# Steps 2 to 5 of each scan chunk 512 columns wide, the gated product in nine pieces between them

### Which function is being tuned?

```python
xr, gate = split(x @ W_in.T); xr = xr + t_emb
xn = layernorm(silu(causal_conv4(xr) + b_conv)) * ln_g + ln_b      # 512 channels
Bm, Cm, dt = split(xn @ W_xproj.T)                                 # 16 states each
Ad = 1 + tanh(dt @ W_dt.T + b_dt) * 0.01 * -tanh(A_log)
Bd = Bm * minimum(norm(xn), 1)
def step(h, (ad, bd, xt, ct)):                                     # h: 16 states x 512 channels
    h = clip(h * ad[:, :, None] + bd[:, :, None] * xt[:, None, :], -10, 10)
    return h, einsum('bd,bdh->bh', ct, h)
out = x + ((y + D * xn) * silu(gate)) @ W_out.T
```

### What was edited?

Steps 2 to 5 of every chunk but the first are done with one sum and one clip of 512 columns each. They count on `s_pre[1]` and `s_h[1]` alone, so the counts of half 0 are worked out anew (`first_halves`). The gated product is cut into nine pieces of 56 or 57 columns: one ahead of step 2, and one behind each of the eight wide instructions. On TensorE `turn_y` and `project_out` stand later in the window, and one part of the convolution earlier; on ScalarE the order of the chunk's instructions is another. In the diff, `steps` is cut to its new order.

```diff
@@ -30,6 +30,8 @@
 MT, KT = DI // 128, DM // 128
 CLIP = 10.0
 DIRECT = 4
+WIDE = range(2, 6)
+PIECES = 2 * len(WIDE) + 1
 COPIED = T - DIRECT
 MAIN = range(2, 14)
 WIDTHS = {"tap": TAPS * MT, "cond": MT * NB, "gain": MT, "beta": MT, "dcol": MT, "alog": 1, "bdt": 1, "round0": 1,
@@ -547,7 +549,7 @@
                 for q in range(4):
                     for e in range(2):
                         if q == 3 or e == 1:
-                            pe.wait_ge(s_h[e], num(i, k, T, 13 + q))
+                            pe.wait_ge(s_h[e], num(i, k, T, 13 + q) - (0 if e else len(WIDE) * (NCH - 1)))
                         else:
                             pe.wait_ge(s_h[1], num(i, k, T, 13 + q))
                         mm = pe.matmul((py[1], pc)[e][32 * q:32 * q + 32, 0:256],
@@ -579,23 +581,22 @@
                 skip(i, k)
                 if c + 2 < NCH:
                     conv(i, k + 2, 0)
-                if c >= 1:
-                    turn_y(i, k - 1)
+                    conv(i, k + 2, 1)
                 if c + 1 < NCH:
                     turn_back(i, k + 1, pv[0])
                     token_coef(i, k + 1)
-                if c + 2 < NCH:
-                    conv(i, k + 2, 1)
                 y_group(i, k, 0)
                 if c + 2 < NCH:
                     conv(i, k + 2, 2)
                 if c >= 1:
-                    project_out(i, k - 1)
+                    turn_y(i, k - 1)
                 if c + 2 < NCH:
                     conv(i, k + 2, 3)
                 if c + 1 < NCH:
                     row_coef(i, k + 1)
                 y_group(i, k, 1)
+                if c >= 1:
+                    project_out(i, k - 1)
                 gate(i, k, min(3, NCH - c))
                 if c == NCH - 1:
                     filler(pv[1], 2)
@@ -668,8 +669,18 @@
 
         @block.vector
         def _(dve):
+            def wide(i, k, s):
+
+                return 2 * i + k >= 1 and s in WIDE
+
+            def first_halves(i, k, s):
+
+                c = 2 * i + k
+                return T * c + s - len(WIDE) * max(c - 1, 0) - (len([q for q in WIDE if q < s]) if c >= 1 else 0)
+
             def scan_pre(i, k, s, e):
-                half = slice(256 * e, 256 * e + 256)
+                columns = slice(0, 512) if wide(i, k, s) else slice(256 * e, 256 * e + 256)
+                before = wide(i, k, s - 1)
                 if s == 0 and e == 0:
                     dve.wait_ge(s_ad, num(i, k, 1, 1))
                     if from_chunk(i, k, 1):
@@ -679,39 +690,56 @@
                 if s == 1 and e == 0 and not from_chunk(i, k, 1):
                     dve.wait_ge(s_v0, 1)
                 if s >= 1 or from_chunk(i, k, 1):
-                    dve.wait_ge(s_h[e], num(i, k, T, s))
+                    if e == 0 and not before:
+                        dve.wait_ge(s_h[0], first_halves(i, k, s))
+                    if e == 1 or before or wide(i, k, s):
+                        dve.wait_ge(s_h[1], num(i, k, T, s))
                 if s >= DIRECT and e == 0:
                     dve.wait_ge(s_v, num(i, k, COPIED, s - DIRECT + 1))
                 direct = DIRECT if from_chunk(i, k, 1) else 2 * DIRECT
                 v = pv[s % DIRECT] if s < direct else xv[k % 2][:, s - DIRECT, :]
-                dve.scalar_tensor_tensor(out=pre[:, half], in0=h[:, (s - 1) % 8, half], scalar=ad[k % 2][:, s:s + 1],
-                                         in1=v[:, half], op0=ALU.mult, op1=ALU.add).then_inc(s_pre[e], 1)
+                done = s_pre[1] if wide(i, k, s) else s_pre[e]
+                dve.scalar_tensor_tensor(out=pre[:, columns], in0=h[:, (s - 1) % 8, columns], scalar=ad[k % 2][:, s:s + 1],
+                                         in1=v[:, columns], op0=ALU.mult, op1=ALU.add).then_inc(done, 1)
 
             def scan_clip(i, k, s, e):
-                half = slice(256 * e, 256 * e + 256)
-                dve.wait_ge(s_pre[e], num(i, k, T, s + 1))
+                columns = slice(0, 512) if wide(i, k, s) else slice(256 * e, 256 * e + 256)
+                if e == 0 and not wide(i, k, s):
+                    dve.wait_ge(s_pre[0], first_halves(i, k, s) + 1)
+                else:
+                    dve.wait_ge(s_pre[1], num(i, k, T, s + 1))
                 if e == 0 and s % 4 == 0 and (s >= 8 or from_chunk(i, k, 1)):
                     dve.wait_ge(s_yg, num(i, k, 4, s // 4 - 1))
-                dve.tensor_scalar(h[:, s % 8, half], pre[:, half], -CLIP, CLIP, ALU.max, ALU.min).then_inc(s_h[e], 1)
-
-            def gated(i, k):
-
-                dve.wait_ge(s_yg, num(i, k, 4, 4))
-                dve.wait_ge(s_sg, num(i, k, 1, 1))
-                if from_chunk(i, k, 1):
-                    dve.wait_ge(s_yt, num(i, k))
-                dve.tensor_tensor(yg[:, :], py[k % 2][:, :], sg[:, :], ALU.mult).then_inc(s_ygs, 1)
+                done = s_h[1] if wide(i, k, s) else s_h[e]
+                dve.tensor_scalar(h[:, s % 8, columns], pre[:, columns], -CLIP, CLIP, ALU.max, ALU.min).then_inc(done, 1)
+
+            def gated(i, k, piece):
+
+                part = slice(512 * piece // PIECES, 512 * (piece + 1) // PIECES)
+                if piece == 0:
+                    dve.wait_ge(s_yg, num(i, k, 4, 4))
+                    dve.wait_ge(s_sg, num(i, k, 1, 1))
+                    if from_chunk(i, k, 1):
+                        dve.wait_ge(s_yt, num(i, k))
+                made = dve.tensor_tensor(yg[:, part], py[k % 2][:, part], sg[:, part], ALU.mult)
+                if piece == PIECES - 1:
+                    made.then_inc(s_ygs, 1)
 
             def pair(i, fixed=None):
                 for k in range(2):
-                    c = 4 if fixed is None else 2 * fixed + k
                     for s in range(T):
-                        for e in range(2):
-                            scan_pre(i, k, s, e)
-                        for e in range(2):
-                            scan_clip(i, k, s, e)
-                        if s == 2 and c >= 1:
-                            gated(i, k - 1)
+                        if wide(i, k, s):
+                            if s == WIDE.start:
+                                gated(i, k - 1, 0)
+                            scan_pre(i, k, s, 0)
+                            gated(i, k - 1, 2 * (s - WIDE.start) + 1)
+                            scan_clip(i, k, s, 0)
+                            gated(i, k - 1, 2 * (s - WIDE.start) + 2)
+                        else:
+                            for e in range(2):
+                                scan_pre(i, k, s, e)
+                            for e in range(2):
+                                scan_clip(i, k, s, e)
 
 
             dve.memset(h[:, 7, :], 0.0).then_inc(s_zero, 1)
@@ act: steps(i, k, c), the new order (conditions on c left as they are) @@
+                scale_v(5); window(k + 2); xn_by_channel(k + 1); scale_v(6); scale_v(7); scale_v(8)
+                square(k + 1); scale_v(9); spread_tokens(k + 1); scale_v(10)
+                y_by_channel(k - 1); xn_by_token(k + 1); conv_silu(k + 2); scale_v(11)
+                step_size(k + 1); row_mean(k + 2); round_weights(k + 1); scale_v(12)
+                row_coef_out(k + 1); row_variance(k + 2); scale_v(13); output(k - 1)
+                scale_v(14); scale_v(15); gate_silu(k); normal(k + 2); scale_v(k + 1, 4)
```

More of the change, by code:

```diff
@@ L932, in steps @@
             def steps(i, k, c):
-                if c >= 1:
-                    scale_v(i, k, 5)
+                scale_v(i, k, 5)
                 if c + 2 < NCH:
@@ L938, in steps @@
                     xn_by_channel(i, k + 1, pv[0])
-                if c >= 1:
-                    scale_v(i, k, 6)
-                    scale_v(i, k, 7)
+                scale_v(i, k, 6)
+                scale_v(i, k, 7)
+                scale_v(i, k, 8)
                 if c + 1 < NCH:
                     square(i, k + 1, pv[0])
-                scale_v(i, k, 8)
+                scale_v(i, k, 9)
+                if c + 1 < NCH:
+                    spread_tokens(i, k + 1)
+                scale_v(i, k, 10)
                 if c >= 1:
@@ L947, in steps @@
                 if c + 1 < NCH:
-                    spread_tokens(i, k + 1)
-                scale_v(i, k, 9)
-                scale_v(i, k, 10)
+                    xn_by_token(i, k + 1, pv[0])
+                if c + 2 < NCH:
+                    conv_silu(i, k + 2)
                 scale_v(i, k, 11)
                 if c + 1 < NCH:
[L953 to L960, removed]
+                    step_size(i, k + 1)
                 if c + 2 < NCH:
@@ L963, in steps @@
                 if c + 1 < NCH:
-                    step_size(i, k + 1)
+                    round_weights(i, k + 1)
+                scale_v(i, k, 12)
+                if c + 1 < NCH:
                     row_coef_out(i, k + 1)
@@ L967, in steps @@
                     row_variance(i, k + 2)
-                if c + 1 < NCH:
-                    round_weights(i, k + 1)
+                scale_v(i, k, 13)
+                if c >= 1:
```

(6 more changed lines are left out.)

### Where does the old version spend its time?

The page is one execution under the profiler, slowest core; times in us unless marked ns, Lnnn a source line. Parts: engine busy times, 40 slices in busy tenths (PEclk is TensorE's granted clock), DMA queues, the critical chain, the costliest instruction groups (busy, mean ns, idle before and its releaser), DMA issues.

```text
span 663.1 us, 16699 instructions
## 1 busy us (share of the span) xinstructions
PE 632.5 (95%) x4475; PEld 425.1 (64%) x4475; DVE 645.4 (97%) x2119; ACT 541.6 (82%) x1373; POOL 126.9 (19%) x195
## 2 busy tenths in 40 slices
PE   9999999999999999999999999999999999999878
PEld 6766667666667666667666667666667666666533
DVE  6699999999999999999999999999999999999996
ACT  3598988888888888888888888888898888898662
POOL 0112211212211212220221220221221121221100
PEclk9999999999999999999999999999999999999689
DMA  5367667867667876667776667875666776665780
GB/s 149 120 178 216 175 182 203 227 177 191 179 174 214 214 196 180 182 173 204 214 203 188 178 174 192 214 229 176 173 178 181 212 229 186 175 185 161 203 221 16
DMA packets 74089, 123.00 MB, mean 185 GB/s; under 512 B 8336, under 2 KB 20904, under 8 KB 74040
## 3 DMA queue, kind: packets, MB, share of 16 engines
q1 hardware_dynamic: 74048, 122.57, 67.2%
HBM read 109.92 MB, written 12.58 MB: 185 GB/s over the span
## 4 chain that ended last, share of the span: by engine, by line
DVE 84%; issue 8%; PE 6%; ACT 1%; DVEq 0%; ACTq 0%
DVE pre L687 55%; DVE h L695 27%; DVE yg L703 3%; PE py L614 1%; PE pc L388 1%; PE pg L348 1%; PE pc L358 1%; PE pv L536 0%; PE py L501 0%; PE pv L570 0%; ACT xv L912 0%; PE pg L513 0%; PE pg L370 0%; PE py L553 0%; ACT xnT L854 0%
## 5 line engine op out<-in xcount | busy, mean ns | idle before, releaser
L687 DVE SCALAR_TENSOR_TENSOR pre<-h,ad,xv 128x256 f32<-128x256 f32 x760 | 331.0, 475 | 0.2
L912 ACT ACTIVATE xv<-xv,bc 128x512 f32<-128x512 f32 x380 | 269.4, 748 | 18.8 <-DMA xv<-xn_scratch 18.7
L695 DVE TENSOR_SCALAR h<-pre 128x256 f32<-128x256 f32 x1024 | 248.4, 283 | 0.0
L358 PEld LDWEIGHTS pc<-diag,xr 128*128 128x128 f32 x992 | 122.7, 192 | 26.9 <-issue 25.2
L358 PE MATMUL pc<-diag,xr 128*128 128x128 f32 x992 | 136.0, 280 | 0.1
L501 PE MATMUL py<-h,cw 128*32 128x512 f32 x992 | 133.0, 608 | 3.2 <-DVE h L695 3.2
L687 DVE SCALAR_TENSOR_TENSOR pre<-h,ad,pv 128x256 f32<-128x256 f32 x264 | 114.2, 473 | 2.9 <-PE pv L452 2.7
L1073 POOL TENSOR_SCALAR ad<-th,acol 128x16 f32<-128x16 f32 x32 | 33.5, 1046 | 204.2 <-ACT th L884 165.7
L348 PEld LDWEIGHTS pg<-xt,win 128*128 128x128 f32 x496 | 57.7, 191 | 22.8 <-issue 22.8
L348 PE MATMUL pg<-xt,win 128*128 128x128 f32 x496 | 63.5, 281 | 0.0
L513 PE MATMUL pg<-wgate,xtb 128*128 128x512 f32 x128 | 63.5, 618 | 0.0
(11 more groups left out here) (127 smaller groups left out, 742.1 us busy)
## 6 DMA issues: line engine op xcount, KB each, us to landing
xv<-xn_scratch SPq DMA_DIRECT2D x380, 256.0 KB, 4.5
xn_scratch<-xn SPq DMA_DIRECT2D x32, 256.0 KB, 2.0
xt<-in_xT SPq DMA_DIRECT2D x32, 128.0 KB, 3.7
xtb<-in_xT SPq DMA_DIRECT2D x32, 128.0 KB, 4.5
out<-fin SPq DMA_DIRECT2D x32, 128.0 KB, 4.2
win<-in_w_in SPq DMA_DIRECT2D x1, 512.0 KB, 3.7
wgate<-in_w_gate SPq DMA_DIRECT2D x1, 512.0 KB, 3.7
wout<-in_w_out SPq DMA_DIRECT2D x1, 512.0 KB, 4.8
```

What stands on the lines that cost most here:

```text
L358: pe.matmul(pc[:, 128 * m:128 * m + 128], xr[k % 2][:, m, 32 * n:32 * n + 128], diag[:, n, m, :], start=(n == 0 and m == 0), stop=False)
L687: dve.scalar_tensor_tensor(out=pre[:, half], in0=h[:, (s - 1) % 8, half], scalar=ad[k % 2][:, s:s + 1], in1=v[:, half], op0=ALU.mult, op1= ...
L695: dve.tensor_scalar(h[:, s % 8, half], pre[:, half], -CLIP, CLIP, ALU.max, ALU.min).then_inc(s_h[e], 1)
L912: act.activation(xv[j][:, n, :], xv[j][:, n, :], ACT.Copy, scale=bc[j][:, s:s + 1]).then_inc(s_v, 1)
```

### What were the times without the change?

| | |
|---|---|
| median of 3 runs | 665.4 us (665.11 to 665.87) |
| the profiled execution's own time | 665.08 us |
| its span in the profile | 663.1 us |
| VectorE (DVE) busy | 645.4 us, 97% |
| TensorE (PE) busy | 632.5 us, 95% |
| ScalarE (ACT) busy | 541.6 us, 82% |
| chain of waits that ended last | DVE 84%, issue 8%, PE 6%, ACT 1% |
| TensorE before `turn_y`, in the chunk at 301 us | 0.81 us idle, released by DVE yg |

### Faster or slower?

New time over old: 0.9945, so faster.

| | before | after |
|---|---|---|
| median of 5 runs each | 665.4 us (664.2 to 666.1) | 661.5 us (660.8 to 662.7) |
| ratio, 95% interval | | 0.9945 [0.9932, 0.9958] |
| the profiled execution's own time | 665.1 us | 661.1 us |
| its span | 663.1 us | 659.0 us |
| VectorE busy | 645.4 us | 639.7 us |

The change makes the kernel 3.9 us faster, 0.55%. In most chunks the distance between two products is the one in the table. Of the 30 distances before, four are 0.15 us longer and one 0.35; of those after, three are 0.11 to 0.16 us longer, and the last but one chunk takes 20.30 us, 0.76 more than the others.

What follows compares the result with a forecast made beforehand. VectorE was taken to set the time, busy 645.4 of 663.1 us. Saving 0.76 and adding 0.58 nets -0.18 us per chunk, counted as -0.15 x 31 = -4.6 us: 661.0 us, between 657.0 and 668.0.

Steps and rivals of the forecast that it cites:

- What the wide form saves: VectorE's sums and clips in four steps: joining two 256-column instructions saves 0.12 us per sum, 0.07 per clip, 0.76 per chunk.
- What the pieces cost: Gated product on VectorE: nine pieces of 57 columns take 1.19 us against 0.61 whole, adding 0.58 us per chunk.
- The late start of 0.17 us: Gated product on VectorE: it starts about 0.17 us late, after three waits, whether whole or in pieces.
- Whether the waits are covered: Between wide instructions on VectorE: slot plus piece, 0.79 us for the sum and 0.47 for the clip, just covers the wait.
- The allowance of up to 0.1 us for second waits: VectorE's steps that also read xv: second waits may expose some 0.05 us three times, taking back up to 0.1.
- The slower side: Wide dependent pairs on VectorE expose 0.1 us in eight places, 0.65 per chunk worse, about 675 us; chance of slower 0.25.
- the new order was taken to cost nothing: TensorE: the product's turn goes behind other work, which removes its wait for the product; no cost was counted.
- ScalarE's part: ScalarE must still have steps 11 to 13 of xv ready, with about a microsecond of room.

### Why the forecast held, and which of its steps missed

The forecast was 661.0 us, 4.6 us saved by -0.15 in each of 31 chunks. Measured were 661.5 and 3.9. The mechanism was right in the steady part of the kernel. A chunk there gained a little more than was counted, and the end of the kernel lost what was put at nothing, so that the size came out right partly by luck.

**The main cause.** VectorE sets the time in the steady part, and a chunk there fell from 19.72 to 19.54 us, -0.18, all on VectorE: with the new order of TensorE and ScalarE alone it stayed at 19.73. Step by step from the kernel before: the new order +1.6 us (666.9), nine pieces between plain steps +15.2 (682.1), the wide form -20.6 (661.5). The gain is the small difference of two large terms.

**What the wide form saves**, said to be 0.76 us per chunk, if sum and clip scale by columns as the product does: measured 0.69 by the chunks (20.23 with plain steps and pieces, 19.54 with wide ones). The sum scales like the product: two of 256 columns hold VectorE 0.78 to 0.80 us and one of 512 columns 0.65 to 0.67, so 0.13 is fixed and a column costs 1.03 ns. The clip does not: two hold it 0.40 us and a wide one 0.33, so a column costs 0.5 ns, but the fixed 0.07 is the one that was estimated. The 0.07 that are missing from 0.76 lie at the first piece: the wide sum behind it starts 0.19 us after it, not 0.12, as it still waits for the second of the two plain clips.

**What the pieces cost**, said to be 0.58 us per chunk (nine pieces at 1.19, less 0.61 for the product whole): measured 0.50. The product whole holds VectorE 0.60 us, and the nine pieces between plain steps take 1.10, 0.12 each where 0.13 was counted. The late start of 0.17 us was counted for both and cancels. Only one of the 31 products in the trace before has it, and it is the one that was read; the others start as soon as the two clips before them allow (0.40 us after the first clip's start):

```profile
324.19 0.49 DVE L695 TENSOR_SCALAR h<-pre 128x256 f32<-128x256 f32 x2
324.59 0.68 DVE L703 TENSOR_TENSOR yg<-py,sg 128x512 f32<-128x512 f32 x1
```

The Trainium skill (Vector Engine (DVE) Microarchitecture Reference, 5.2 Measured stream behaviour on trn2) gives 1.0417 ns per column plus about 75 ns per instruction for the built-in one- and two-source operations. The trace agrees for the pieces (an estimate from the page's figures is 0.134 us for 57 columns, measured 0.12 to 0.13). For the sum, which also reads a scalar per partition, the measured fixed part is 0.13 us, and for the clip the measured column is 0.5 ns; there the measurement decides.

**Whether the waits are covered.** Said: a dependent instruction starts 0.03 us after the end of the one before, and a piece just fills that. Both are shown: with the product whole and nothing between the wide instructions each starts 0.03 to 0.04 us after the other's end, a wide step takes 1.24 us, and with two pieces in it 1.25. Without the pieces between them the chunk is 20.01 us and the kernel takes 675.2. The allowance of up to 0.1 us for second waits on the steps that read `xv`, of which 0.03 was counted, was not paid: their wide steps take 1.25 and 1.24 us like the others.

**The slower side.** The strongest way to the other side was a wait of 0.1 us exposed at each of eight places, "0.65 us per chunk worse", with 675 us. That sum doesn't come out: 31 x 0.65 is 20 us, which makes about 681 us from the forecast or 686 from the kernel before. That the kernel with the product whole took 675.2 us is therefore no agreement with it.

The Trainium skill (VectorE: DVE Perf Modes, Rules for kernel authors) advises for chained VectorE operations to "Minimize op *count*, not sems". Here the form with eight fewer instructions per chunk was the slower one, 675.2 against 661.5 us, as the eight stood between dependent instructions; on the sums and clips alone, which the wide form halves, the rule and the runs agree.

**The step that failed: the new order was taken to cost nothing.** It was looked at in a steady window alone. There TensorE's wait for the product (0.81 us in one chunk) goes as said, and a wait of about 0.4 us for the recurrence before a sum of `y` comes in its place, without making VectorE wait. In the last chunk the order moves TensorE's projection behind the second group of `y`, next to the gate and the filler. With the order alone VectorE then waits 2.66 us for TensorE before the last product where it waited 0.61, and the kernel takes 666.9 us, 1.6 more than before; with the old order in this one window it takes 664.6 and waits 0.61 again. The granted clock has a part in it: in the kernel after it is 0.53 from 637 to 647 us, which is the lower of the two levels (1.2 GHz) for nearly all of the stretch, where before it is 0.83. Just before, TensorE had stood waiting for VectorE for 3.2, 1.35 and 1.3 us. These are the rows of that stretch and of the projection in it, each before and then after (window, us | TensorE, weight loads, VectorE, ScalarE, GpSimd busy | granted clock, DMA share, GB/s):

```profile
637.00:647.00 10.00, 7.36 (x48) 4.78 (x40) 10.00 (x34) 5.21 (x8) 0.00 (x0) 0.83 0.91 228
644.97 2.34 PE L536 MATMUL pv<-wout,ygT 128*128 128x256 f32 x8
```

```profile
637.00:647.00 10.00, 7.93 (x34) 5.37 (x35) 10.00 (x35) 2.81 (x6) 0.00 (x0) 0.53 0.00 0
643.07 3.51 PE L538 MATMUL pv<-wout,ygT 128*128 128x256 f32 x8
```

The stretch is the same in time and not in work: in the kernel after VectorE began its last chunk 6.6 us earlier. How much of the wait each of the two, place and clock, makes in the changed kernel stays open: with only its last projection moved forward the wait was 1.35 us and the time the same within its noise. From 640.19 us to the last sums TensorE has no gap, and 1.88 us of that are the filler, two matmuls whose result nobody reads; what the kernel takes without it was not tried.

**The last chunk but one.** It was counted like the others and takes 0.76 us more: VectorE starts 0.41 us late at a step that reads `xv` and 0.38 late at the first sum of the last chunk, for TensorE's `pv`. With the new order alone this chunk took 19.73 us, with the product whole behind step 5 20.01, as in the steady part of each; with the pieces between plain steps it took 21.10 where 20.23 is usual. It was seen only where the pieces are; why stays open.

**ScalarE's part.** `xv` was said to be ready with about a microsecond of room. In the steady part VectorE never waits for it; the only two waits, 0.3 and 0.4 us, lie in the last two chunks.

**The order is needed all the same.** With wide steps and pieces but the old order of TensorE and ScalarE the kernel takes 794.3 us: the product is complete only after step 5, TensorE stands before its transposes for 98 us in all, and VectorE then waits 91 us for TensorE's sums of `y`. A chunk at the full granted clock took 22.1 us there, and one at 0.81 26.45.

**Why the size came out right.** 31 x 0.18 = 5.6 us is more than the 4.6 that were counted. The end of the kernel gave 3.4 us back: 0.76 in the last chunk but one, 0.5 in the last and 2.15 behind it. Another 0.6 us was gained because the trace before has more chunks that are slightly longer than the rest. That makes about 2.8. In the two profiles the first sum also starts 1.4 us earlier after, at an opening that varies by 1.5 us in kernels that begin alike; how much of this the medians hold isn't shown. Their difference of 3.9 has an interval from 2.8 to 4.5 us, so it should not be read closer than that.

### What carries over to other kernels?

Take a serial chain's price from the distances between starts, at two widths, and split it into columns and fixed cost: joining two instructions saves one fixed cost, and every piece cut from other work to cover the wait costs one. Joining dependent instructions pays only if something independent stands between them that must be done anyway; price the form with nothing between them as well. After a reordering, read the last window separately, where the neighbours that hid the new place are missing.

### What did the runs show of the hardware?

Two VectorE instructions that don't depend on each other overlap by 0.08 us (0.21 us long, next start 0.13 later), while a dependent one starts 0.03 to 0.04 us after the other's end. The difference, about 0.12 us, is nearly the whole price of a piece of 57 columns, so eight of the nine pieces were almost free in the wide steps and cost 0.12 us each between plain ones.

TensorE's share of a chunk can be read at several granted clocks in the kernel with wide steps and the old order. The same work was busy for 19.09 us at 1.00, 20.7 at 0.93, 22.3 at 0.87 and 23.4 at 0.81, and the chunk grew by the same amounts, with 3.0 us idle each time.

The opening varied: the first sum started between 23.6 and 25.1 us, with six of TensorE's first matmuls taking 4.41 us in one profile and 5.49 in another of the same instructions, so profiles of two kernels can differ by over a microsecond before either has reached the code that was changed.
